# Loading the first two expert blocks' rows during the shared experts

**Trace summary.** The page is one execution under the profiler, slowest core; times in us unless marked ns, Lnnn a source line. Parts: engine busy times, 40 slices in busy tenths (PEclk is TensorE's granted clock), DMA queues, the critical chain, the costliest instruction groups (busy, mean ns, idle before and its releaser), DMA issues.

```text
span 2555.8 us, 38438 instructions; the slowest of 8 cores (2539.5 to 2555.8 us)
## 1 busy us (share of the span) xinstructions
PE 2326.0 (91%) x15444; PEld 1233.7 (48%) x15444; DVE 703.1 (28%) x1161; ACT 494.7 (19%) x799; POOL 591.5 (23%) x376
## 2 busy tenths in 40 slices
PE   0049998889999999999978999999999999999999
PEld 0048787774544444444434444444444444444444
DVE  2876576553332320000000111111111111111142
ACT  6535565542222000000000111111011001111000
POOL 1056676646553022100000000000000000000120
PEclk9989999999999999999988999999999999999999
DMA  9024445457767337210082356435352623524982
GB/s 307 4 67 109 106 125 140 122 155 256 240 222 237 131 132 252 93 37 29 20 335 88 119 185 238 184 116 203 107 222 91 239 91 123 206 110 171 301 285 104
DMA packets 135184, 402.72 MB, mean 158 GB/s; under 512 B 21440, under 2 KB 70160, under 8 KB 130400
## 3 DMA queue, kind: packets, MB, share of 16 engines
q1 hardware_dynamic: 109024, 231.52, 28.4%
q0 software_dynamic: 25984, 168.74, 18.2%
HBM read 512.11 MB, written 108.27 MB: 243 GB/s over the span
## 4 chain that ended last, share of the span: by engine, by line
PE 83%; issue 4%; ACT 4%; POOL 3%; DMA 3%; DVE 2%; SPq 1%; DVEq 0%; ACTq 0%; POOLq 0%
PE ps L484 25%; PE py L469 13%; PE ps L362 9%; PE ps L373 7%; PE py L439 6%; PE ps L380 6%; PE ps L278 3%; PE py L306 2%; PE py L529 2%; PE ps L514 2%; PE ps L512 2%; PE py L293 2%; POOL E L1069 2%; PE py L257 2%; PE ps L257 2%
## 5 line engine op out<-in xcount | busy, mean ns | idle before, releaser
L278 PE MATMUL ps<-GP,E 32*128 32x128 f32 x4096 | 142.1, 284 | 141.5 <-POOL GP L1085 118.3
L484 PE MATMUL ps<-X1a,XTE 128*128 128x512 f32 x512 | 223.9, 595 | 0.2 <-ACT XTE L657 0.2
L362 PE MATMUL ps<-U 128*128 128x512 f32 x512 | 222.4, 592 | 0.0
L484 PE MATMUL ps<-X1b,XTE 128*128 128x512 f32 x512 | 222.4, 592 | 0.0
L484 PE MATMUL ps<-X1c,XTE 128*128 128x512 f32 x480 | 208.5, 592 | 0.0
L775 DVE TENSOR_TENSOR MB<-ps,MK 128x512 f32<-128x512 f32 x256 | 180.7, 778 | 98.2 <-PE ps L278 98.1
L278 PEld LDWEIGHTS ps<-GP,E 32*128 32x128 f32 x4096 | 128.1, 193 | 155.8 <-issue 155.7
L373 PE MATMUL ps<-XT,WS 128*128 128x512 f32 x384 | 171.6, 600 | 3.7 <-DVE HTS L869 3.7
L1085 POOL TENSOR_TENSOR GP<-E,CB 128x1024 f32<-128x1024 f32 x64 | 146.8, 2293 | 111.2 <-ACT E L562 82.4
L380 PE MATMUL ps<-XT,WS 128*128 128x512 f32 x384 | 168.8, 592 | 0.0
L1069 POOL TENSOR_TENSOR E<-LA,IO 128x1056 f32<-128x1056 f32 x64 | 133.1, 2080 | 145.4 <-DVE LA L734 127.5
(11 more groups left out here) (236 smaller groups left out, 2524.4 us busy)
## 6 DMA issues: line engine op xcount, KB each, us to landing
LAB<-lad SPq DMA_DIRECT2D x64, 512.0 KB, 4.6
xsd<-ZB SPq DMA_DIRECT2D x47, 512.0 KB, 5.4
XS<-xsd SPq DMA_DIRECT2D x47, 512.0 KB, 5.5
ysd<-YB SPq DMA_DIRECT2D x47, 512.0 KB, 2.9
U<-xo SPq DMA_DIRECT2D x16, 512.0 KB, 19.9
U<-xg SPq DMA_DIRECT2D x16, 512.0 KB, 17.4
ytd<-YST SPq DMA_DIRECT2D x256, 32.0 KB, 1.9
U<-ytd SPq DMA_DIRECT2D x32, 256.0 KB, 7.5
```

What stands on the lines that cost most here:

```text
L278: ins = t.matmul(PS[q][:, g * 128:g * 128 + 128], past, GP[b % 4][r, k * 128:k * 128 + 128], start=nh == 0, stop=nh == 1, tile_position=(3 ...
L362: ins = t.matmul(PS[2 * (ti % 2) + h][:, :], yg_tile(tt, dcc, k), wot_block(dcc, h), start=dcc == 0, stop=dcc == 7, skip_group_check=True)
L484: ins = t.matmul(PS[2 + h][:, :], XTE[:, c * 128:(c + 1) * 128], X1[s % 3][:, o:o + 512], start=c == 0, stop=c == 7, skip_group_check=True)
```

**Starting point.**

| what | value |
|---|---|
| median of 3 runs | 2567.28 us (2558.16 to 2739.11) |
| the profiled execution's own time | 2557.32 us |
| its span, slowest core (core 6) | 2555.8 us |
| spans of the 8 cores | 2539.5 to 2555.8 us |
| TensorE busy | 2326.0 us, 91% of the span |
| VectorE, ScalarE, GpSimd busy | 28%, 19%, 23% |
| TensorE's share of the chain that ended last | 83% |

**Reference program.**

```python
x = x + attn(layernorm(x))          # state-space scan, output projection
xf = layernorm(x).reshape(-1, 1024)
weights, idx = gate(xf)             # top 2 of 16 experts
h1 = einsum('td,edi->tei', xf, We1) + be1
h3 = einsum('td,edi->tei', xf, We3) + be3
yo = einsum('tei,eid->ted', silu(h1) * h3, We2) + be2
y = einsum('te,ted->td', combine, yo)
z = silu(xf @ ws1 + bs1) * (xf @ ws3 + bs3) @ ws2 + bs2
out = x + y + z
```

**Change tried.** The two first loads of `XS` move forward in SyncE's program, from behind the last store of `partd` to the ninth step (n == 8) of the loop that feeds the down-projections. Their wait for all scatters (`st_sc`) moves with them; the wait for `t_hs` 24 is replaced by one for the save of `XT3` (`st_xt3`). Nothing else changes.

```diff
@@ -1273,6 +1273,13 @@
                 if n >= 2:
                     y.wait_ge(st_pt[n % 2], 16 * (n // 2))
                 y.dma_start(out=half_buf(ZST, n), in_=rows(xb1d, n)).then_inc(ld_xb[n % 2], 16)
+                if n == 8:
+
+                    for b2 in range(2):
+                        y.wait_ge(st_sc[b2], 256)
+                    y.wait_ge(st_xt3, 16)
+                    for s in range(2):
+                        y.dma_start(out=XS[s][:, :], in_=rows(xsd, sorted_id(s))).then_inc(ld_xs[s], 16)
                 if n >= 1:
                     y.wait_ge(v_zs, n)
                     y.dma_start(out=rows(partd, n - 1), in_=half_buf(ZST, n - 1)).then_inc(st_pt[(n - 1) % 2], 16)
@@ -1284,11 +1291,6 @@
                 return (bass.AP(V2[hf], 0, [[4096, 128], [1024, 4], [1, 1024]]),
                         bass.AP(ws2.tensor, hf * 512 * D, [[D, 128], [128 * D, 4], [1, D]]))
 
-            for b2 in range(2):
-                y.wait_ge(st_sc[b2], 256)
-            y.wait_ge(t_hs, 24)
-            for s in range(2):
-                y.dma_start(out=XS[s][:, :], in_=rows(xsd, sorted_id(s))).then_inc(ld_xs[s], 16)
             for s in range(NSLOT):
                 y.wait_ge(t_xe, 2 * s + 2)
                 if s + 2 < NSLOT:
```

**Predicted.** TensorE was taken to bound the kernel; 24.9 us less waiting for rows and 1.7 us from the clock were summed to 26.5 us. From 2557 to 2567 us before, the forecast was 2536 us, 80% range 2526 to 2548.

**After the run.** New time over old: 0.9912, so faster.

| | before | after |
|---|---|---|
| median | 2580.31 us (6 runs, 2558.16 to 2739.11) | 2541.57 us (6 runs, 2535.73 to 2546.52) |
| ratio | 1 | 0.9912, 95% interval 0.9883 to 0.9941 |
| span of the profiled execution, core 6 | 2555.8 us | 2539.0 us |

The ratio is a gain of 0.88%; of 2557 us that is 22.5 us, with an interval of 15 to 30 us. The change makes the kernel faster, by less than 2%. In some executions the four cores of one die had a lower granted clock: such runs are in the medians but not in the ratios, and of two experiments' profiles only cores 4 to 7, the undisturbed die, are read.

What follows compares the result with a forecast made beforehand.

Steps and rivals of the forecast that it cites:

- TensorE's one stop was the load of the first two expert blocks' rows: Between last shared down-projection and first expert matmul: TensorE stops only for this load; moved earlier, 1.7 us remains of 26.6.
- The rows were slow because the weights' gathers stood with them on the DMA engines: Before the first expert block: weights' gathers lie ahead of the rows' load, which lands 22.46 us after issue.
- The clock gives back 1.7 us: First expert block: without the idle stretch, clock no longer at 0.50; it took 15.39 us, the next 13.73.
- The wait does not move to the weights: First expert blocks: weights arrive in time; the strongest rival has them late too, time staying at 2562 us; no separate chance.
- The sum is 26.5 us, all on the path: From shared down-projections into expert blocks: 24.9 us from the removed stop plus 1.7 us from the clock, all saved.
- The time: Whole kernel: 2536 us, from 2557 to 2567 before; within 2% at 0.96, over 2% faster 0.02, slower 0.02.

**Why the prediction was right in its mechanism and too large in its sum.**

- **TensorE's one stop was the load of the first two expert blocks' rows: right, and the main cause of the gain.** Before, TensorE waited 24.8 to 28.6 us by core for them. With the change they are asked for at 1155.74 us on core 6, the wait is gone on every core, and the first expert block starts 1.54 us after the last shared down-projection (forecast: 1.7). Measured from the end of that down-projection to the first matmul of the fourth expert block, the cores gained 22.8 us on average, and the timed runs show 0.88%, 22.5 us.
- **The rows were slow because the weights' gathers stood with them on the DMA engines: right.** It was mostly the third block's pair: with the kernel before and only that pair held back, the rows took 6.2 us in place of 22.5 (core 6), and TensorE waited 6.9 to 10.3 us on the four cores read.
- **The clock gives back 1.7 us: right for the first block, then lost again.** On core 6 its 32 matmuls took 13.97 us instead of 15.38. But the second block's took 15.41 instead of 13.90, since TensorE's pause now stands ahead of the second; from 1349 to 1354 us the granted clock was 0.50, the lower of its two levels.
- **The wait does not move to the weights: right.** In none of the changed kernels did TensorE wait for weights in the first four blocks on any core.
- **"The sum is 26.5 us, all on the path": this step failed.** Core 6 gained 20.4 us there. The forecast followed TensorE alone and put nothing for a wait of VectorE's. But VectorE, which makes `HE` from the first block's products, may not touch them before the last store of the shared experts' sums (`partd<-ZST`) has landed, for its buffers `T1E` and `SLE` share memory with `ZST`. Before, this wait cost nothing, since the rows landed later still. With the change the store ends it: issued at 1331.44 us, landing 17.7 us later, it left TensorE idle for 6.07 us on core 6 (3.1 to 9.0 us by core, where 1.6 is the normal hand-over), and the lower clock behind that pause took 1.5 us from the second block. With the two buffers laid elsewhere the distance from the last down-projection to the fourth block fell from 68.68 to 62.27 us on core 6, and to the same 62.3 us on all cores. That is 26.8 us under the kernel before on core 6, the forecast sum to 0.3 us; so the term that the sum lacked is this wait, 6.4 us with its clock. (The sum's own terms, 24.9 and 1.7 us, make 26.6.)
- **The wait could have been seen in the trace before.** There the last store was issued at 1327.18 us and took 15.6 us, up to 1342.8. By the forecast's own terms the first block's products would be ready at about 1341.4 us, so VectorE would have to wait for the store, 1.4 us at the least.
- **The time.** Forecast was 2536 us from 2557 to 2567, with a range of 2526 to 2548, and no change beyond 2% either way at 0.96. The median, 2541.57 us, lies in the range and the gain is under 2%; its interval ends at 0.9941, so it is clear of noise. That the time came so near is in part luck. The sum was read from core 6, whose wait for the rows was the shortest of the eight; with the buffers moved the cores' mean gain would be 29.3 us (91.5 less 62.3). The longer waits of the other cores made up for almost half of the term that was missing. The timed runs, with their 15 to 30 us, cannot tell 22.5 from 26.5 us; the traces do.

The store is slow for the same reason as the rows were: with the gather pair issued only after it had landed, it took 4.2 us instead of 17.7. The Trainium skill, on the page DMA: Bandwidth & Descriptors, section Queues, rings and completion order, says that each DMA engine takes turns between the queues it has work for, a packet at a time. The traces agree, down to the times. Kernel before, core 6, 1326.3 to 1350.2 us (queue: packets, MB, share of the engines; then transfers: KB each, us to landing):

```profile
q0 software_dynamic: 288, 7.34, 74.6%
q1 hardware_dynamic: 407, 1.51, 15.4%
...
partd<-ZST SPq DMA_DIRECT2D x1, 512.0 KB, 15.6
X1c<-wc,IDX POOLq DMA_INDIRECT x1, 16.2
X2c<-wc,IDX POOLq DMA_INDIRECT x1, 22.2
```

The pair of gathers (queue q0) is 288 packets of some 25 KB on average, and a load or store of 0.5 MB on SyncE's queue (q1) is 144 packets of some 3.6 KB; a store of `partd` alone in the queues is these 144 packets, 0.52 MB, in 2.9 us. Turn by turn, the store then ends about when half of the pair's packets are through, and the rows, next in SyncE's queue, when all are. So it came out: the last store landed 0.1 to 1.9 us after the pair's first gather `X1c`, on every core and in both kernels, and the first rows of the kernel before 0.1 to 0.4 us after the second, `X2c`, on the six cores where both landings can be read.

**What to carry to other kernels.**

When a wait is taken off the path, look at every engine that takes part in the next step, VectorE and ScalarE too, and at what their program waits for there, buffers laid over one another above all: a wait that was covered by the old one shows no time of its own in the trace before, but when the awaited transfer landed can be read there. Small transfers that something waits for should be issued well ahead of a burst of large ones, or the burst held back a few microseconds for them; both were worth some 20 us of 2557 here, and holding back the gathers that are needed latest cost nothing measurable in these traces. A lead alone is not enough if the transfer then falls among other small ones that form a chain: with the rows loaded 40 us ahead of their use but inside the burst, the rows were in time and the chain behind them was late.

**What the runs showed of the hardware that was not expected.**

A 0.5 MB transfer beside the gathers took four to six times as long as without them: some 15 to 25 us for a store of `partd` while gathers were in flight, against 4.2 us for the last store with the third block's pair held back until it had landed. The longest, 24.7 and 25.5 us, stood behind 1 MB of rows in their own queue. By the landings, packets count there more than bytes: the last store, of 0.5 MB, landed within 2 us of a 4.7 MB gather of the other queue that was issued 0.8 to 2.7 us ahead of it.

The position of a 1 MB load inside the burst also mattered more than its size suggests: put 15 us behind the first gathers instead of 120 us ahead of them, it came in time itself, but the distance to the fourth block was 75.4 us on average instead of 68.1, the same four cores of each profile.

A short pause of TensorE costs more than its length: after the waits for `HE` of 3.1 to 9.0 us the second block's 32 matmuls took 15.07 to 16.49 us by core, where after 1.6 us they took 13.90 us on all cores of the two kernels without the wait for the store. The cost did not go by the length of the pause: 16.49 us followed a pause of 3.8 us, and 15.24 one of 8.5.
